# The inverse root of q and k on VectorE in place of GpSimd, with the norm moved up

**Profiler page.** The page is one execution under the profiler, slowest core; times in us unless marked ns, Lnnn a source line. Parts: engine busy times, 40 slices in busy tenths (PEclk is TensorE's granted clock), DMA queues, the critical chain, the costliest instruction groups (busy, mean ns, idle before and its releaser), DMA issues.

```text
span 535.6 us, 14465 instructions
## 1 busy us (share of the span) xinstructions
PE 474.7 (89%) x5504; PEld 401.5 (75%) x5504; DVE 340.2 (64%) x783; ACT 269.6 (50%) x586; POOL 306.5 (57%) x649
## 2 busy tenths in 40 slices
PE   0566665999999999999999999999999999889977
PEld 0555555777987789778977798878977897669866
DVE  4468555777677775777577767777577756733431
ACT  2355454666456653665356645665366635540330
POOL 1445555777557765677467755776567746730340
PEclk9997767999999999999999999999999999989999
DMA  6067444443443444644453344444453444300101
GB/s 215 0 159 174 84 87 88 81 72 70 82 99 62 78 82 82 108 71 80 81 119 71 68 79 103 62 81 80 83 109 67 80 80 100 59 3 1 39 0 40
DMA packets 117083, 42.58 MB, mean 79 GB/s; under 512 B 102944, under 2 KB 116256, under 8 KB 117024
## 3 DMA queue, kind: packets, MB, share of 16 engines
q1 hardware_dynamic: 112800, 37.50, 36.9%
q10 hardware_dynamic: 4224, 4.19, 2.3%
HBM read 12.32 MB, written 4.19 MB: 31 GB/s over the span
## 4 chain that ended last, share of the span: by engine, by line
PE 53%; DVE 21%; issue 8%; ACT 8%; POOL 4%; DMA 2%; SPq 2%; DVEq 0%; ACTq 0%
PE bank L297 16%; PE bank L299 14%; PE bank L298 14%; DVE hb L690 5%; DVE hb L685 3%; ACT hb L511 3%; DVE qk L614 3%; DVE yn L660 2%; PE bank L363 2%; PE bank L348 2%; DVE q L624 2%; ACT oT L500 2%; DMA kT<-kz 2%; PE bank L373 1%; ACT h_hi L515 1%
## 5 line engine op out<-in xcount | busy, mean ns | idle before, releaser
L776 POOL TENSOR_TENSOR h_lo<-hb,h_hi 128x512 fp32r<-128x512 f32 x64 | 82.2, 1285 | 59.3 <-ACT h_hi L515 59.3
L297 PE MATMUL bank<-yT_hi,wup_hi 128*128 128x512 f32 x256 | 105.4, 412 | 0.0
L298 PE MATMUL bank<-yT_lo,wup_hi 128*128 128x512 f32 x256 | 102.0, 398 | 0.0
L299 PE MATMUL bank<-yT_hi,wup_lo 128*128 128x512 f32 x256 | 101.6, 397 | 0.0
L461 ACT ACTIVATE p<-bank 128x512 f32<-128x512 f32 x128 | 69.4, 597 | 22.3 <-PE bank L348 21.4
L297 PE MATMUL bank<-wdn_hi,h_hi 128*128 128x256 f32 x256 | 74.1, 289 | 4.8 <-issue 4.8
L297 PE MATMUL bank<-wqkv_hi,tT_hi 128*128 128x256 f32 x192 | 64.2, 334 | 11.4 <-DVE yT_lo L666 6.0
L685 DVE SCALAR_TENSOR_TENSOR hb<-hb,bank 128x512 f32<-128x512 f32 x64 | 44.0, 687 | 45.9 <-ACT hb L511 45.8
L299 PE MATMUL bank<-wdn_hi,h_lo 128*128 128x256 f32 x256 | 71.9, 281 | 0.0
L298 PE MATMUL bank<-wdn_lo,h_hi 128*128 128x256 f32 x256 | 71.8, 281 | 0.0
L767 POOL TENSOR_TENSOR kz<-qk,kz 128x256 f16<-128x256 f32 x64 | 47.3, 757 | 31.9 <-ACT kz L494 31.9
(11 more groups left out here) (69 smaller groups left out, 953.0 us busy)
## 6 DMA issues: line engine op xcount, KB each, us to landing
xbuf<-x SPq DMA_DIRECT2D x32, 128.0 KB, 2.1
cbuf<-ctx_in SPq DMA_DIRECT2D x32, 128.0 KB, 2.2
out<-obuf ACTq DMA_DIRECT2D x8, 512.0 KB, 2.9
stage<-w_up SPq DMA_DIRECT2D x4, 512.0 KB, 4.7
kT<-kz SPq DMA_TRANSPOSE x64, 4.4
stage<-w_down SPq DMA_DIRECT2D x2, 512.0 KB, 4.9
stage<-w_qkv SPq DMA_DIRECT2D x2, 384.0 KB, 3.6
qT<-q SPq DMA_TRANSPOSE x32, 3.3
```

The costliest lines, as they stand in the source:

```text
L297: mm(o, lh, rh, start=first, stop=False)
L298: mm(o, lh, rl, start=False, stop=False)
L299: return mm(o, ll, rh, start=False, stop=last)
L776: g.tensor_tensor(h_lo[:, c, :], hb[:, c % 3, :], h_hi[:, c, :].bitcast(F32), ALU.subtract).then_inc(S["h_lo_done"], 1)
```

**Old kernel.**

| what | value |
|---|---|
| time, median of 3 runs | 538.13 us (537.24 to 540.28) |
| profiled execution | 537.76 us |
| span of its trace | 535.6 us |
| TensorE matmul busy | 474.7 us (89%) |
| VectorE (DVE) busy | 340.2 us (64%) |
| GpSimd (POOL) busy | 306.5 us (57%) |
| ScalarE (ACT) busy | 269.6 us (50%) |
| chain that ended last | PE 53%; DVE 21%; issue 8%; ACT 8%; POOL 4% |

**Task.**

```python
def rmsnorm(t): return t * rsqrt(mean(t * t, -1) + 1e-6)
# x, ctx: (64, 64, 256) float32; 32 heads of 8
n = layernorm(x)
q, k, v = heads(n @ Wq.T), heads(ctx @ Wk.T), heads(ctx @ Wv.T)
p = softmax(rmsnorm(q) @ rmsnorm(k).T * 8 ** -0.5)
x = x + tanh(g_xattn) * merge(p @ v)
m = layernorm(x)
x = x + tanh(g_ffn) * ((silu(m @ w_gate.T) * (m @ w_up.T)) @ w_down.T)   # hidden 1024
```

**Change tried.**

`rqk`, the inverse root of the mean squares of q and k (64 per token), is refined from its integer guess on VectorE by a third-order step of four operations and a Newton step of three, each 128x64. Before, GpSimd did three Newton steps of four operations. The constants are scaled so that a common factor is left, which `SCALE` of the exponential takes out. On VectorE the seven operations and `qk_norm` stand behind the slot's first feed-forward event; `qk_norm` stood behind the third.

```diff
-RSQRT_BITS = float(0x5F3759DF - (1 << 22))
-NEWTON = 3
-SCALE = float(HD) ** -0.5
+RSQRT_BITS = float(0x5F3759DF)
+HALLEY = 3.0 / 8
+NEWTON_SHIFT = -3.0 / HALLEY ** 2
+ROOT = -2.0 / HALLEY ** 3
+SCALE = float(HD) ** -0.5 / ROOT ** 2
...
-            def half_means(s):
+            def mean_squares(s):
...
-                v.tensor_scalar(half_ms[:, :], ss[:, :], RMS_EPS, 0.5, ALU.add, ALU.mult).then_inc(S["half_ms_done"], 1)
+                v.tensor_scalar(ms[:, :], ss[:, :], RMS_EPS, None, ALU.add).then_inc(S["ms_done"], 1)
...
+            def halley_step(s):
+
+                dve.wait_ge(S["seeded"], s.done())
+                v.tensor_tensor(nt[:, :], ms[:, :], rqk[:, :], ALU.mult).then_inc(S["nt1"], 1)
+                dve.wait_ge(S["nt1"], s.done())
+                v.tensor_tensor(nt[:, :], nt[:, :], rqk[:, :], ALU.mult).then_inc(S["nt2"], 1)
+                dve.wait_ge(S["nt2"], s.done())
+                v.scalar_tensor_tensor(out=nt[:, :], in0=nt[:, :], scalar=-10.0 / 3, in1=nt[:, :],
+                                       op0=ALU.add, op1=ALU.mult).then_inc(S["nt3"], 1)
+                dve.wait_ge(S["nt3"], s.done())
+                v.scalar_tensor_tensor(out=rqk[:, :], in0=nt[:, :], scalar=5.0, in1=rqk[:, :],
+                                       op0=ALU.add, op1=ALU.mult).then_inc(S["halley"], 1)
+
+            def newton_step(s):
+
+                dve.wait_ge(S["halley"], s.done())
+                v.tensor_tensor(nt[:, :], ms[:, :], rqk[:, :], ALU.mult).then_inc(S["nt4"], 1)
+                dve.wait_ge(S["nt4"], s.done())
+                v.tensor_tensor(nt[:, :], nt[:, :], rqk[:, :], ALU.mult).then_inc(S["nt5"], 1)
+                dve.wait_ge(S["nt5"], s.done())
+                v.scalar_tensor_tensor(out=rqk[:, :], in0=nt[:, :], scalar=NEWTON_SHIFT, in1=rqk[:, :],
+                                       op0=ALU.add, op1=ALU.mult).then_inc(S["rqk_done"], 1)
+
             def qk_norm(s):
-                dve.wait_ge(S["newton"], s.done(0, NEWTON))
+                dve.wait_ge(S["rqk_done"], s.done())
...
                 run(first_norm, s)
                 ffn_event(s.back(2), 0)
+                run(halley_step, s.back(1))
+                run(newton_step, s.back(1))
+                run(qk_norm, s.back(1))
                 run(inverses, s.back(3))
...
                 ffn_event(s.back(2), 2)
-                run(qk_norm, s.back(1))
                 run(q_high, s.back(1))
...
             def emit(s):
                 run(variance, s, mv1, ve1, "1")
                 run(rstd, s, ve1, rstd1, "1")
-                run(newton, s.back(1), 0)
-                run(newton, s.back(1), 1)
-                run(newton, s.back(1), 2)
```

More of the change, by code:

```diff
@@ L141, in flamingo_block @@
         neg_half = sb("neg_half", [P, 1])
-        one_and_half = sb("one_and_half", [P, 1])
         eps = sb("eps", [P, 1])
@@ L155, in flamingo_block @@
         sq = sb("sq", [P, 2 * DIM])
-        ss, half_ms, rqk, nt = (sb(n, [P, 2 * HEADS]) for n in ("ss", "half_ms", "rqk", "nt"))
+        ss, ms, rqk, nt = (sb(n, [P, 2 * HEADS]) for n in ("ss", "ms", "rqk", "nt"))
         qk32 = sb("qk32", [P, 2 * DIM])
@@ L202, in flamingo_block @@
             bn1 mv1_done ve1_done rstd1_done xn_done tr_done tT_hi_done tT_lo_done qk_done v_done
-            sq_done ss_done half_ms_done seeded newton nt1 nt2 nt3 norm_done hi_q hi_k lo_q lo_k qT_done kT_done
+            sq_done ss_done ms_done seeded halley nt1 nt2 nt3 nt4 nt5 rqk_done norm_done hi_q hi_k lo_q lo_k qT_done kT_done
             v_taken s_done p_done pv_done oT_done o_done rinv_done attn_done x1_done bn2 mv2_done ve2_done rstd2_done yn_done
@@ L557, in _ @@
             v.memset(kz_flat[:, :], 0.0).then_inc(S["kz_zeroed"], 1)
-            v.memset(one_and_half[:, :], 1.5)
             v.memset(neg_half[:, :], -0.5).then_inc(S["const_made"], 1)
@@ L597, in sums_of_squares @@
                 v.tensor_reduce(ss[:, :], sq[:, :].rearrange("p (h d) -> p h d", d=HD), AX.X, ALU.add).then_inc(S["ss_done"], 1)
-            def half_means(s):
+            def mean_squares(s):
                 dve.wait_ge(S["ss_done"], s.done())
-                v.tensor_scalar(half_ms[:, :], ss[:, :], RMS_EPS, 0.5, ALU.add, ALU.mult).then_inc(S["half_ms_done"], 1)
+                v.tensor_scalar(ms[:, :], ss[:, :], RMS_EPS, None, ALU.add).then_inc(S["ms_done"], 1)
             def guess(s):
-                dve.wait_ge(S["half_ms_done"], s.done())
-                v.tensor_scalar(rqk[:, :].bitcast(I32), half_ms[:, :].bitcast(I32), -0.5, RSQRT_BITS,
+                dve.wait_ge(S["ms_done"], s.done())
+                v.tensor_scalar(rqk[:, :].bitcast(I32), ms[:, :].bitcast(I32), -0.5, RSQRT_BITS,
@@ L702, in emit @@
                 run(sums_of_squares, s.back(1))
-                run(half_means, s.back(1))
+                run(mean_squares, s.back(1))
                 run(guess, s.back(1))
@@ L746, in rstd @@
                 g.tensor_tensor(r[:, :], ve[:, :], neg_half[:, 0:1], ALU.pow).then_inc(S["rstd" + n + "_done"], 1)
[L748 to L761, removed]
             def k_low(s):
```

**Outcome.** Slower: a run takes 3.0% more time than it did.

The changed kernel takes 555.98 us (median of 4 runs, 553.25 to 557.33), beside 539.2 us for the kernel before (4 runs): 1.030 times as long, 95% interval 1.0231 to 1.0368. The forecast was 560 us with a range of 548 to 570 us.

The account below looks back on a forecast made before the run. The prediction took VectorE's chain to set the pace in each group's third and fourth slots, TensorE in the first. It summed 538 us, plus 26 for the seven operations, minus 4 at the start, to 560 us, range 548 to 570.

Parts of the forecast that it names:

- VectorE sets the pace in the slots with three gate/up pairs: Third and fourth slots of a group: the chain that ended last runs through VectorE's gate multiply, up multiply and q/k norm.
- the seven operations lie on that chain: Third and fourth slots: the new operations stand between first gate and first up multiply, adding about 1.65 us a slot.
- moving the norm within the slot is even: Third and fourth slots: the norm's 0.7 us only shifts to before the first up multiply, even by the slot's end.
- The price of one operation: On VectorE, 64 columns take an estimated 0.22 us plus about 0.04 us per semaphore; seven take 1.5 to 1.8 us.
- the count: Eight groups with two VectorE-paced slots each: 16 times 1.65 us, about 26 us added.
- the second slot of a group absorbs the new work in its waits: VectorE waits of 0.48 and 1.07 us take most of the 2.4 us put ahead of them: about nothing added.
- the first is TensorE's: First slot of a group: TensorE sets the pace, so the change adds nothing there.
- the beginning, before the feed-forward part sets in: At the kernel's start, the shorter path to the norm may give back some 4 us.
- removing GpSimd's twelve small operations takes nothing from the chain: Third and fourth slots: GpSimd's twelve run beside VectorE's chain and end before the norm's turn, so removing them gains nothing.
- The strongest way to the other side: Gate slots: VectorE's waits for ScalarE absorb the operations, the norm's absence saves 0.7 us in 24 slots, about 522 us; faster 0.07.

**Why the prediction was right, and where its sum was off.**

The main cause of the longer time is that seven short operations were put on VectorE, whose work was itself the chain, right behind the wait that could have held most of them. With these seven left out, and all else as changed, the kernel took 527.9 us, 28 us less than the 556.0 us of the change; with the same seven moved ahead of the gate multiply, into VectorE's wait for the tanh, it took 538.9 us, no different from the kernel before.

Point by point:

- That VectorE sets the pace in the slots with three gate/up pairs, and that the seven operations lie on that chain: right. The chain after holds all seven, and each such slot with a norm grew by 1.56 us, from 14.60 to 16.16 us, at a full TensorE clock in both.
- That moving the norm within the slot is even: right. With the norm put back alone the time was 555.7 us, and such a slot 16.21 us.
- The price of one operation, put at 0.22 us from wider ones and 0.04 us for the semaphore: right. It measured 225 ns busy and 0.26 us from start to start, 1.81 us for seven up to the start of the norm. The two terms add up to 1.82 us; the forecast took 1.65 us, the middle of a range from 1.5 to 1.8. With the norm back in its old place, where the last of the seven is not waited for, they put 1.65 us between the two multiplies and 1.61 us on the slot. What the forecast did not ask is whether the price hangs on GpSimd: with twelve spare operations running there, the same operation took 308 to 366 ns on the mean and the slot grew by 0.73 us more. That GpSimd was emptied by the same change kept the price true, and no step of the forecast said so.
- The term that was mis-sized is the count. The prediction took 16 such slots, two for each of eight groups. Only 13 of them hold the new operations: the feed-forward part runs behind, so when the last three come there is no pair left to normalise. 13 times 1.56 us is 20.3 us, in place of 26.
- That the second slot of a group absorbs the new work in its waits, and that the first is TensorE's: right. These 14 slots together changed from 198.1 to 197.3 us.
- That the beginning, before the feed-forward part sets in, would give back some 4 us by a shorter path to the norm: it gave 2.9 us, and the path is shown for little of it. The norm's wait for GpSimd, 1.35 to 1.90 us a slot, was gone, but the three slots that had it became only 0.6 us shorter together. With the seven operations left out the beginning gave 8.8 us, so they were on the chain there as well.
- That removing GpSimd's twelve small operations takes nothing from the chain of the slots with three pairs: right to 0.1 us a slot. With the seven left out and GpSimd empty, a slot took 14.49 us, beside 14.60 with the twelve.
- The strongest way to the other side, in which the waits for the tanh absorb the operations and the time falls to about 522 us, failed on order: in the third and fourth slots the first wait, of about 1.2 us, ends with the gate multiply, and the operations stood behind it. The next wait, 0.63 us before and after, follows the first up multiply by way of ScalarE, so it moved with the operations and took none of them in. With the operations ahead of the gate multiply, the first wait took most of them: the slot was 14.68 us, 0.2 us above that without them.

The sum of the traces: 20.3 us in 13 slots, 2.9 back at the beginning, 1.5 in one slot without new operations whose TensorE clock was granted at 0.80 in place of 0.89, 1.7 back in the rest: 17.1 us between the spans.

**What to carry to other kernels.**

Where an engine works through a fixed order, ask of each added operation whether it stands ahead of a wait or behind it. The same seven operations cost 28 us behind the wait for the tanh and 11 us ahead of it, beside the kernel without them, and 7.5 of those 11 lie at the beginning, where there is no such wait. Taking twelve operations from GpSimd, which was off the chain, gave nothing in the slots that count (14.49 beside 14.60 us); yet putting twelve back made the seven on VectorE slower, so an engine off the chain can still slow the one that is on it. And before multiplying a price by a count of slots, look for the slots at either end of the pipeline that don't hold the work.

**What the runs showed of the hardware.**

Short VectorE operations that read two operands from SBUF ran slower beside GpSimd's: 366 in place of 225 ns (the first product of the second step, mean of 32), while GpSimd's own took about 0.3 us, and about 0.4 us from start to start, in that kernel and in the kernel before. The gate multiply with one operand in PSUM did not change (685 and 684 ns). The Trainium skill, page "SBUF — State Buffer", section "Who interferes with whom", says that a VectorE instruction with two SBUF inputs contends with a GpSimd instruction that reads SBUF; the trace agrees.

The mean granted clock of TensorE fell from 0.971 to 0.954 with the change. Nearly all of the fall lies ahead of the first `yT_lo`, where it went from 0.95 to 0.77 and the stretch still became 2.3 us shorter; the full slots had 1.00 in both. It was 0.955 in the kernel with the seven operations ahead of the gate multiply, which took the time of the kernel before. A lower mean is not free, though: over the 13 runs of the kernel before, the three with a mean of 0.971 took 537.8 to 538.4 us and the three with 0.941 to 0.945 took 541.8 to 543.1 us. Which is the cause of which was not tested.
